# A two-layer decoder on eight cores: three of an expert's four down chunks in f16 halves instead of two

## What was changed

Of an expert's four chunks three are now halved, at positions 0, 1 and 3, and the one at position 2 stays in fp32. The weights' columns are assigned so that the halved ones are the first three blocks of 128: the load of high halves and the split take 384 of an expert's 512 down columns, where they took 256. Thus eight chunks pass from the fp32 way to the f16 way, each with a VectorE copy and a GpSimd subtraction more.

```diff
-        halved = [(0, n) for n in range(0, E * D0, 2)]
+        halved = [(0, n) for n in range(E * D0) if n % D0 != 2]
         by_vector = halved + [(1, n) for n in range(E * F1)]
...
         def column(f, n):
 
-            return n if f else n // D0 * D0 + (0, 2, 1, 3)[n % D0]
+            return n if f else n // D0 * D0 + (0, 1, 3, 2)[n % D0]
...
             def split(n):
                 down = W_DN0 // PART <= n < W_GA1 // PART
-                at = slice(n * PART, n * PART + (PART // 2 if down else PART))
+                at = slice(n * PART, n * PART + (3 * D if down else PART))
...
             def load_hi(n):
 
                 into, of = (x[:, n * LOAD:(n + 1) * LOAD].rearrange("p (e k) -> p e k", k=PART) for x in (wmix[:, 0], t["wmix"]))
-                half_of = PART // 2 if W_DN0 // LOAD <= n < W_GA1 // LOAD else PART
-                pool.dma_start(into[:, :, 0:half_of], of[:, :, 0:half_of]).then_inc(wmix_hi_in[n], 16)
+                split_of = 3 * D if W_DN0 // LOAD <= n < W_GA1 // LOAD else PART
+                pool.dma_start(into[:, :, 0:split_of], of[:, :, 0:split_of]).then_inc(wmix_hi_in[n], 16)
```

## What the kernel has to compute

```python
gates = jax.nn.softmax(x @ Wg + bg, axis=-1)
hmid = jax.nn.relu(jnp.einsum('bsh,ehd->bsed', x, W1) + b1)   # E = 8, d = 512
eout = jnp.einsum('bsed,edh->bseh', hmid, W2) + b2
y = jnp.einsum('bse,bseh->bsh', gates, eout)
return x + y
```

## The kernel as it stood

| | |
|---|---|
| time, median of 3 | 137.92 us (137.82 to 138.04) |
| the profiled execution's own time | 138.16 us |
| span of its slowest core (6) | 136.3 us |
| spans of all cores | 133.3 to 136.3 us |
| TensorE busy | 120.6 us, 88% of the span |
| TensorE weight loads (PEld) | 88.1 us, 65% |
| VectorE, ScalarE, GpSimd busy | 82.3, 63.0, 50.3 us |
| core 6, 50 to 70 us: TensorE, VectorE, ScalarE, GpSimd busy | 20.0, 10.15, 12.79, 8.84 us |
| granted TensorE clock there | 1.00 |

### One profiled run, no edit

How to read it: one execution, slowest core, us unless ns; L and a number is a source line. 1 busy time by engine, 2 the same in 40 slices (tenths; PEclk the granted TensorE clock), 3 DMA queues, 4 the chain that set the end, 5 groups by cost and what they waited for, 6 DMA issues and landing times.

```text
span 136.3 us, 2992 instructions; the slowest of 8 cores (133.3 to 136.3 us)
## 1 busy us (share of the span) xinstructions
PE 120.6 (88%) x1087; PEld 88.1 (65%) x1087; DVE 82.3 (60%) x264; ACT 63.0 (46%) x179; POOL 50.3 (37%) x78
## 2 busy tenths in 40 slices
PE   6099998999998989999996999999997878999950
PEld 1067643678474768999993658756682327999940
DVE  0044696574562554465547596446938976969583
ACT  3012414772524567466642877255892514433300
POOL 8201680305999263344559990000003240000002
PEclk9999999999999999999999999999999999999998
DMA  3999999999999990000000000000000000000001
GB/s 61 205 281 305 319 255 269 292 231 163 156 170 274 339 332 29 0 5 0 0 0 0 5 0 0 5 0 5 5 0 0 0 0 0 5 0 0 5 2 39
DMA packets 3967, 12.80 MB, mean 94 GB/s; under 512 B 488, under 2 KB 1904, under 8 KB 3056
## 3 DMA queue, kind: packets, MB, share of 16 engines
q1 hardware_dynamic: 1744, 8.16, 19.0%
q0 software_dynamic: 1632, 2.62, 12.9%
q10 hardware_dynamic: 576, 1.81, 4.9%
HBM read 15.09 MB, written 0.13 MB: 112 GB/s over the span
## 4 chain that ended last, share of the span: by engine, by line
PE 66%; DVE 18%; DMA 4%; ACT 4%; POOL 3%; issue 3%; POOLq 0%; ACTq 0%
PE bank_x L628 8%; PE bank_a L380 5%; DMA head<-in_head 4%; PE bank_b L495 4%; PE bank_c L370 3%; PE bank_a L481 3%; PE bank_c L628 3%; POOL rstd L1162 3%; PE bank_a L370 3%; PE bank_b L481 3%; PE bank_b L373 2%; PE bank_b L374 2%; PE bank_b L375 2%; DVE stats L808 2%; PE bank_a L407 2%
## 5 line engine op out<-in xcount | busy, mean ns | idle before, releaser
L380 PE MATMUL bank_a<-idle 128*128 128x512 f16 x95 | 30.0, 399 | 1.2 <-DVE idle L1125 1.2
L1153 POOL TENSOR_TENSOR wmix<-wmix 128x512 f16<-128x512 f32 (+1 forms) x24 | 23.1, 998 | 11.2 <-DMA wmix<-in_wmix 11.2
L1162 POOL TENSOR_TENSOR rstd<-ve,half 128x1 f32<-128x1 f32 x8 | 4.6, 572 | 47.4 <-DVE ve L818 47.3
L1168 POOL TENSOR_TENSOR h<-h 128x256 f16<-128x256 f32 x16 | 10.9, 681 | 14.8 <-DVE h L996 14.7
L628 PE MATMUL bank_x<-wmix,h 128*128 128x128 f32 x96 | 14.7, 276 | 0.0
L380 PEld LDWEIGHTS bank_a<-idle 128*128 128x128 f16 x95 | 9.8, 110 | 7.2 <-DVE idle L1125 1.2
L996 DVE TENSOR_SCALAR h<-bank_a,head 128x256 f32<-128x256 f32 x16 | 7.7, 484 | 8.5 <-ACT h L770 8.5
L628 PEld LDWEIGHTS bank_x<-wmix,h 128*128 128x128 f32 x96 | 12.6, 192 | 0.2
L370 PE MATMUL bank_x<-head 128*128 128x128 f32 x12 | 4.1, 338 | 6.0 <-DMA head<-in_head 3.3
L770 ACT ACTIVATE h<-bank_a,head 128x256 f16<-128x256 f32 x16 | 7.6, 475 | 3.9 <-PE bank_a L375 3.9
L772 ACT ACTIVATE h<-bank_b,head 128x256 f32<-128x256 f32 x16 | 7.6, 475 | 3.8 <-PE bank_b L375 3.7
(11 more groups left out here) (218 smaller groups left out, 290.4 us busy)
## 6 DMA issues: line engine op xcount, KB each, us to landing
wmix<-in_wmix SPq DMA_DIRECT2D x7, 1024.0 KB, 14.3
wmix<-in_wmix POOLq DMA_DIRECT2D x4, 512.0 KB, 21.0
watt<-in_watt ACTq DMA_DIRECT2D x1, 900.0 KB, 17.1
watt<-in_watt ACTq DMA_DIRECT2D x1, 584.0 KB, 10.7
wmix<-in_wmix POOLq DMA_DIRECT2D x2, 256.0 KB, 20.3
head<-in_head SPq DMA_DIRECT2D x1, 287.5 KB, 6.0
watt<-in_watt ACTq DMA_DIRECT2D x1, 256.0 KB, 6.6
watt<-in_watt SPq DMA_DIRECT2D x1, 256.0 KB, 9.6
```

The costliest lines, as they stand in the source:

```text
L380: mm(banks[x][i][:], idle[:, 0:P], idle[:], start=True, stop=True)
L1153: g.tensor_tensor(wmix[:, 1, at], wmix32[:, at], wmix[:, 0, at], ALU.subtract).then_inc(*wmix_lo.done(n))
L1162: g.tensor_tensor(rstd[:, i], ve[:, i], half[:], ALU.pow).then_inc(*pool_did[i].done(name))
L1168: g.tensor_tensor(h16[:, n % HIDDEN, 1], h32[:, n % HIDDEN], h16[:, n % HIDDEN, 0], ALU.subtract).then_inc(*lo_done.done(c))
```

## A guess before measuring

TensorE was taken to set the pace in mixture 0: 0.67 us saved before the last up matmul less 0.16 us at the end, net 0.5 us, other work hidden if it fits. Expected 137.4 us, range 136.9 to 138.1.

## Timing with the edit

Slower: a run takes 0.91% more time than it did.

The changed kernel took 139.59 us (median of 20 runs, 138.33 to 141.52), the kernel before 137.93 us (median of 20 runs on the same chip). The ratio is 1.0091, 95% interval 1.0061 to 1.0122: about 1.25 us slower, where 0.5 us less was forecast.

What follows compares the result with a forecast made beforehand.

Steps and rivals of the forecast that it cites:

- What a chunk is worth: Mixture 0's down matmuls on TensorE: a chunk takes 0.45 us in fp32, 0.33 halved, so each converted one saves 0.11 us.
- Six experts' savings before the last up matmul: Mixture 0 on TensorE: six experts save 0.11 us each before the last up matmul, 0.67 us together.
- The tail: End of mixture 0: the last chunk also needs VectorE's copy and GpSimd's low half, ending at 72.15 instead of 71.99, costing 0.16 us.
- The length of the splits: GpSimd ahead of mixture 0: eight splits widen by 128 columns, 2.0 us more, ending at 47.3 instead of 45.3 us.
- The 0.5 to 1 us of delay by the larger loads: Ahead of mixture 0: f16 loads grow by half in a saturated stretch, delaying the split that waited 5.23 us.
- the longer splits are hidden: Ahead of mixture 0: splits end at 47.3 us, first low half starts at 48.55; load delay nearly uses up the margin.
- The strongest way to the other side: Start of mixture 0: splits or loads over a microsecond later, first low halves hold TensorE, about 138.5 us; slower 0.14.

## Review

### Why the prediction was wrong

The measured outcome, 0.91% or about 1.25 us slower, comes in the main from GpSimd's weight splits. They take 2.0 us longer, end at 45.8 to 47.4 us instead of 44.0 to 45.5, and so reach into the start of mixture 0, where they cost 0.35 us on four cores and 1.1 on four. With the wider loads and splits alone, all matmuls as before, the stage (first up to last down matmul of mixture 0) took 25.7 to 26.8 us instead of 25.36 (26.14 on one core), and the cores with a mean granted clock of at least 0.976 had a median span of 135.3 us instead of 134.7. The second part is at the exit, between the last down matmul and the layer norm: 0.5 us on every core. With the fp32 chunk put last in its expert that part was gone, and with it 0.5 us inside the stage; the stage and the stretch behind it together, up to mixture 1's first up matmul, took 66.93 us, as without the change (66.92), where the change had made them 67.95.

- **What a chunk is worth** (0.45 us in fp32, 0.33 in halves, so 0.11 saved): right for a chunk, too large in the sum. An expert's period fell from 2.87 to 2.76 us. Six experts' savings before the last up matmul, 0.67 us, were forecast; 0.33 came. Of the difference 0.23 us is a delay of one halved down product, right behind the addition of the gate biases: two additions of VectorE (0.49 us) stand ahead of the fp32 copies, and GpSimd's low halves come after those. That this is what held it is read from the order of times; no run removed the additions. The other 0.1 us is at the fp32 chunk behind the bias matmuls, and its reason stays open. With the fp32 chunk last in its expert neither delay came.
- **The tail** (the last chunk now needs VectorE and GpSimd too, 0.16 us): right, 2.48 against 2.33 us from the last up product to the filler matmuls behind the stage.
- **The length of the splits** (2.0 us more, ending at 47.3 us on core 6): right, 12.97 to 14.95 us, and 47.36 us. The 0.5 to 1 us of delay by the larger loads did not come: the fifteen splits start at 30.9 to 32.4 us, before at 31.0 to 32.3.
- **The step that failed: that the longer splits are hidden, because they end at 47.3 us and the first low half starts only at 48.55.** It looked at what stands behind the splits on GpSimd and not at what runs beside them on VectorE. The gate multiplications (L951, eight elements, SBUF to SBUF) took 0.64 us, or 0.89 and 0.77, under a split, against 0.23 alone. The copies behind them came late, and TensorE's fifth up product, whose bank the first copy must have read, waited 0.54 or 1.33 us instead of 0.2. The Trainium skill, "SBUF — State Buffer", section "Who interferes with whom", says that VectorE and GpSimd share a pair of ports, that whichever issues first has the pair for its whole instruction while the other is fully blocked, and that `tensor_scalar` in its two-port mode contends for it, as does a VectorE instruction with two SBUF inputs against a GpSimd instruction that reads SBUF. The trace agrees: the same instruction with its eight elements in PSUM took 0.23 us while a split ran.
- **One core was read for eight.** Core 6, the slowest, enters the stage last (first up matmul at 46.8 us) and by the forecast kept 1.25 us of margin; it lost 0.35 us all the same. The others entered at 42.7 to 46.5 us, their splits ending at about the same time (44.0 to 45.5 us, core 6's at 45.3), and core 2 already showed the collision: 26.14 us of stage in the kernel before. After the change four cores, all entering before 44.7 us, lose 1.1 us at the entry, and the four others, three of them later, 0.35.
- **The collision is not the whole entry.** With the gates' input in PSUM, TensorE waited 1.0 or 1.9 us, not 0.4, for the first low half instead, on six of eight cores (one of these lost more when its clock fell), and the ratio was still 1.007 (1.0016 to 1.0125). What counts is when the splits end.
- **The exit was a second step that failed: it was not in the sum at all.** With the last low half later against the stage's end, GpSimd's two key blocks end 0.5 us later against it. An addition of two weight rows in SBUF (L1095), which VectorE does between the last weighing and the layer norm, ends 0.15 us behind them: it takes 0.94 us instead of 0.44. With this addition put behind the layer norm, the statistics started 0.65 us after the weighing instead of 1.38, and the stretch to mixture 1 took 41.2 us instead of 41.9 on most cores. With that edit the kernel before took 41.2 us as well, so the 0.5 us were gone whole.
- **The strongest way to the other side** was named as late splits (about 138.5 us): near the cause, but the splits came no later than forecast, and it had the first low halves hold TensorE. In the changed kernel the wait for the first low half was 0.40 us, as before; what held TensorE was VectorE's copy.

The sum by measured terms: entry +0.35 or +1.1, savings -0.33, tail +0.16, exit +0.5, so +0.7 or +1.45 us by core; the medians of the two stretches together rose by 1.0 us (66.92 to 67.95); the 0.2 us from there to the measured 1.25 were not traced. The granted clock is not the main cause: it was 1.00 from the first up to the last down matmul on all cores of both traces, and in the 12 of 20 executions of the changed kernel in which no core's mean clock was below 0.976 the median was 139.05 us, still 1.1 us over 137.93. Cores below 0.976 come without the change too, in 26 of 44 executions on two chips. Whether the change makes them more frequent was not settled.

### What to carry to other kernels

Before calling work on GpSimd hidden, look for VectorE instructions beside it that work from SBUF alone: here the gate multiplication grew from 0.23 us to as much as 0.89 at the start of the stage, and the row addition from 0.44 us to 0.94 behind it. Look for short ones on VectorE's path whose duration differs from core to core (0.23 against 0.79 us), since each may be waiting out a GpSimd instruction. When an off-path engine's queue grows, list what stands behind it at both ends of the stage and compare times on all cores: the one that is slowest may be the one with the most margin. Of several equal chunks, leave the one with the shortest chain of engines last: with the fp32 chunk last the two stretches took 66.93 us, with it third 67.95.

### What the runs showed of the hardware

- A VectorE instruction on 128 x 8 elements took 0.23 us alone and up to 1.01 us beside GpSimd's splits, of 0.91 us for 384 columns and 1.16 for 512 (with the wider splits alone, core 3); one of 128 x 128 with two SBUF inputs took up to 1.18 us when it stood behind the layer norm, beside those of mixture 1. With its eight elements in PSUM the first took 0.23 us while a split ran.
- A granted clock of 0.81 from 117.4 to 120.2 us on, until near the end, came on pairs of neighbouring cores (0 and 1 in the changed kernel, 4 and 5 or 6 and 7 in others, up to three pairs at once), while cores beside them stayed at 1.00. On such a core mixture 1 took 19.8 to 20.3 us instead of 17.79.
- In the experiment with the gates' input in PSUM, TensorE stood idle for 1.9 us on core 2, and the granted clock there then fell to 0.5 for 3.4 us, from 49.8 us on: the stage took 28.3 us. The same idle time on two other cores was followed by no fall, and those took 26.7 us.
